# Slot attention with a mixture-of-experts layer: the gate products of the old slots in fp16 high and low parts, two small operations moved to ScalarE, and new orders on every engine

### Which function is being tuned?

```python
x = x + slot_attention(layernorm(x), ctx)        # x (32, 56, 128), ctx (32, 1500, 128), fp32
x = x + moe(layernorm(x))                        # 8 experts, top 2, 128 -> 512 -> 128, gelu

def slot_attention(slots, P):                    # slots (b, 56, 128), P (b, 1500, 128)
    Pn = rmsnorm(P, input_norm_w)
    k_proj, v_proj = Pn @ Wk.T, Pn @ Wv.T
    for _ in range(3):
        q_proj = rmsnorm(slots, slot_norm_w) @ Wq.T
        scores = einsum('bkd,bmd->bkm', q_proj, k_proj) * D ** -0.5
        attn = softmax(scores, axis=-2)
        attn = attn / (sum(attn, axis=-1, keepdims=True) + 1e-6)
        updates = einsum('bkm,bmd->bkd', attn, v_proj)
        slots = gru_cell(updates, slots)
    return slots

def gru_cell(x, h):
    gx, gh = x @ wih.T + bih, h @ whh.T + bhh    # three gates each: r, z, n
    r, z = sigmoid(xr + hr), sigmoid(xz + hz)
    n = tanh(xn + r * hn)
    return (1 - z) * n + z * h
```

### What does the change do?

The slots' gate weights are split once into fp16 high and low parts, multiplied by 64 (`slot_weights_hi`, `slot_weights_lo`), and the slots of each step too (`first_h_hi`, `first_h_lo` for the first four steps, `h_hi`, `h_lo` for the later eight). `gates_of_slots` then does 9 fp16 matmuls (3 gates, 3 products of parts) instead of 3 fp32 ones. The factor 64 is carried by the update weights, the halved bias and the scales of the three tanh calls. The gate z is made of its tanh by ScalarE (`z_of_tanh`) instead of by the first operation of GpSimd's `keep_slots`. The high part of the query is copied by ScalarE (`qk_hi`) from the fp32 query, instead of being multiplied again by VectorE. The lists of calls of TensorE, ScalarE, GpSimd and VectorE are in a new order throughout.

```diff
-CTX_UP, QK_UP, ATTN_UP, W_UP = 64.0, 64.0, 2.0 ** 15, 64.0
+CTX_UP, QK_UP, ATTN_UP, W_UP, GATE_UP = 64.0, 64.0, 2.0 ** 15, 64.0, 64.0
...
+        h16 = sb("h16", [128, 2, NB, SLOTS], F16)
+        wh16 = sb("wh16", [128, 2, 3 * D], F16)
...
+                pe.wait_ge(h16_ready, s + 1)
+                if s == 0:
+                    pe.wait_ge(wh_ready, 1)
                 for k, (part, cols) in enumerate(((0, GATE_R), (1, GATE_Z), (2, GATE_HN))):
-                    mm = pe.matmul(bank_of(s)[:, cols], wh_t[:, part * D:(part + 1) * D], h[:, s % NB, :],
-                                   start=(k == 0), stop=False, skip_group_check=True)
+                    for n, (wp, hp) in enumerate(PRODUCTS):
+                        mm = pe.matmul(bank_of(s)[:, cols], wh16[:, wp, part * D:(part + 1) * D], h16[:, hp, s % NB, :],
+                                       start=(k == 0 and n == 0), stop=False, skip_group_check=True)
                 mm.then_inc(ghn_mm, 1)
...
             turn_first_slots()
             query_key_product()
             first_queries()
-            value_gate_product()
             turn_ctx(0, HI)
             turn_ctx(0, LO)
+            value_gate_product()
+            spread_first_rstd()
             turn_ctx(1, HI)
-            spread_first_rstd()
             turn_ctx(1, LO)
             turn_ctx(2, HI)
             gates_of_slots(0)
             scores(0, 0)
+            scores(0, 1)
             turn_ctx(2, LO)
-            scores(0, 1)
             turn_ctx(3, HI)
             shift(0, 0)
             scores(1, 0)
+            turn_ctx(3, LO)
             shift(0, 1)
-            turn_ctx(3, LO)
             turn_ctx(4, HI)
-            gates_of_slots(1)
             scores(1, 1)
...
+            def slot_weights_hi():
+                act.wait_ge(gru_loaded, DMA)
+                nc.scalar.mul(wh16[:, HI, :], wh_t[:, :], GATE_UP).then_inc(wh_hi_ready, 1)
+
+            def first_h_hi():
+                act.wait_ge(first_h_ready, NB)
+                nc.scalar.copy(h16[:, HI], h[:, :, :]).then_inc(h16_hi_ready, NB)
+
+            def h_hi(s):
+                act.wait_ge(h_ready, s - NB + 1)
+                wait_reuse(act, ghn_mm, s - NB + 1)
+                nc.scalar.copy(h16[:, HI, s % NB, :], h[:, s % NB, :]).then_inc(h16_hi_ready, 1)
...
+            def qk_hi(s):
+                act.wait_ge(q32_ready, s + 1)
+                wait_reuse(act, scores_ready, halves_done(s - NB, 1))
+                nc.scalar.copy(qk[:, HI, s % NB, :], bank_of(s)[:, Q_COLS]).then_inc(qk_hi_ready, 1)
...
-                                     bias=half_rz[:, 1:2], scale=0.5).then_inc(gates_tanh, 1)
+                                     bias=half_rz[:, 1:2], scale=0.5 / GATE_UP).then_inc(gates_tanh, 1)
                 nc.scalar.activation(bank_of(s)[:, GATE_R], bank_of(s)[:, GATE_R], ACT.Tanh,
-                                     bias=half_rz[:, 0:1], scale=0.5).then_inc(gates_tanh, 1)
+                                     bias=half_rz[:, 0:1], scale=0.5 / GATE_UP).then_inc(gates_tanh, 1)
+
+            def z_of_tanh(s):
+                act.wait_ge(gates_tanh, 2 * s + 1)
+                wait_reuse(act, cand_scaled, s - 1)
+                wait_reuse(act, zh_ready, s - 1)
+                nc.scalar.activation(z_gate[:, s % 2, :], z_tanh[:, s % 2, :], ACT.Copy, bias=0.5, scale=0.5).then_inc(z_ready, 1)
 
             def candidate(s):
                 act.wait_ge(npre_ready, s + 1)
                 cand = bank_of(s)[:, GATE_XN]
-                nc.scalar.activation(cand, cand, ACT.Tanh, bias=vec[:, BIH_N:BIH_N + 1])\
+                nc.scalar.activation(cand, cand, ACT.Tanh, bias=vec[:, BIH_N:BIH_N + 1], scale=1.0 / GATE_UP)\
...
             root_ctx(0)
+            first_h_hi()
             root_ctx(1)
             copy_first_q()
             square_ctx(2)
             square_ctx(3)
             rows_hi(0)
+            root_batch(1)
+            slot_weights_hi()
+            square_ctx(4)
+            rows_hi(1)
+            square_ctx(5)
             copy_turned(0, HI)
-            root_batch(1)
-            rows_hi(1)
-            square_ctx(4)
+            rows_hi(2)
...
             square_h(6)
-            exponentials(4, 1)
+            weights_hi(5)
             attn_hi(4, 0)
-            halve_ghn(4)
-            weights_hi(5)
             copy_q(6)
             gate_tanh(3)
             attn_hi(4, 1)
             exponentials(5, 0)
+            z_of_tanh(3)
+            qk_hi(6)
             candidate(3)
+            h_hi(6)
+            weights_hi(6)
             halve_ghn(5)
             square_h(7)
             exponentials(5, 1)
+            weights_hi(7)
+            attn_hi(5, 0)
             copy_q(7)
-            attn_hi(5, 0)
-            exponentials(6, 0)
+            h_hi(7)
...
+            def first_h_lo():
+                pool.wait_ge(h16_hi_ready, NB)
+                nc.gpsimd.tensor_tensor(h16[:, LO], h[:, :, :], h16[:, HI], ALU.subtract).then_inc(h16_ready, NB)
+
+            def h_lo(s):
+                pool.wait_ge(h16_hi_ready, s + 1)
+                nc.gpsimd.tensor_tensor(h16[:, LO, s % NB, :], h[:, s % NB, :], h16[:, HI, s % NB, :], ALU.subtract)\
+                    .then_inc(h16_ready, 1)
...
-                pool.wait_ge(gates_tanh, 2 * s + 1)
-                wait_reuse(pool, cand_scaled, s - 1)
-                nc.gpsimd.tensor_scalar(z_gate[:, s % 2, :], z_tanh[:, s % 2, :], 0.5, 0.5, ALU.mult, ALU.add)\
-                    .then_inc(z_ready, 1)
                 pool.wait_ge(z_ready, s + 1)
                 wait_reuse(pool, h_ready, s - 1)
                 nc.gpsimd.tensor_tensor(zh[:, s % 2, :], z_gate[:, s % 2, :], h[:, s % NB, :], ALU.mult).then_inc(zh_ready, 1)
...
             rstd_rows(2, 0, 2)
-            clear_hidden()
             make_eps_rows()
+            first_h_lo()
             first_rstd_h()
...
             def normed_q(s):
                 q = bank_of(s)[:, Q_COLS]
                 dve.wait_ge(rstd_spread, s + 1)
-                wait_reuse(dve, scores_ready, halves_done(s - NB, 1))
-                nc.vector.tensor_tensor(qk[:, HI, s % NB, :], q_cols[:, s % NB, :], bank_of(s)[:, RSTD_COLS], ALU.mult)\
-                    .then_inc(qk_hi_ready, 1)
                 nc.vector.tensor_tensor(q, q_cols[:, s % NB, :], bank_of(s)[:, RSTD_COLS], ALU.mult).then_inc(q32_ready, 1)
...
+            def slot_weights_lo():
+                dve.wait_ge(wh_hi_ready, 1)
+                nc.vector.scalar_tensor_tensor(out=wh16[:, LO, :], in0=wh_t[:, :], scalar=GATE_UP,
+                                               in1=wh16[:, HI, :], op0=ALU.mult, op1=ALU.subtract).then_inc(wh_ready, 1)
...
-                nc.vector.tensor_scalar(half_bhn[:, :], vec[:, BHH_N:BHH_N + 1], 0.5, None, ALU.mult)
-                nc.vector.tensor_scalar(value_scale[:, :], vec[:, INPUT_W:INPUT_W + 1], D ** 0.5 / (CTX_UP * RSTD_UP), None, ALU.mult)
+                nc.vector.tensor_scalar(half_bhn[:, :], vec[:, BHH_N:BHH_N + 1], 0.5 * GATE_UP, None, ALU.mult)
+                nc.vector.tensor_scalar(value_scale[:, :], vec[:, INPUT_W:INPUT_W + 1], GATE_UP * D ** 0.5 / (CTX_UP * RSTD_UP), None, ALU.mult)
...
             half_constants()
             first_statistics()
-            scale_vectors()
             norm_first_slots()
             copy_first_slots()
+            scale_vectors()
             sum_squares(0)
             scale_query_key()
             sum_squares(1)
             refine_rstd(0)
             refine_rstd(1)
             scale_ctx(0)
+            scale_ctx(1)
             first_sums_of_squares()
             sum_squares(2)
             sum_squares(3)
-            scale_ctx(1)
             rows_lo(0)
             refine_batch(1)
+            slot_weights_lo()
+            copy_turned(0)
+            sum_squares(4)
             rows_lo(1)
-            sum_squares(4)
             sum_squares(5)
-            copy_turned(0)
             first_normed_q()
...
             qk_lo(5)
+            invert_denominators(4, 1)
             new_slots(2)
             invert_sums(3)
+            divide_update(3)
             divide(4, 0)
-            divide_update(3)
-            denominators(4, 1)
             sum_of_squares(6)
             maxima(5, 0)
-            invert_denominators(4, 1)
             divide(4, 1)
+            maxima(5, 1)
             reset_slots(3)
-            maxima(5, 1)
+            normed_q(6)
             before_candidate(3)
             denominators(5, 0)
-            normed_q(6)
+            qk_lo(6)
             scale_candidate(3)
             invert_denominators(5, 0)
-            qk_lo(6)
             new_slots(3)
             divide(5, 0)
             invert_sums(4)
+            divide_update(4)
...
```

More of the change, by code:

```diff
@@ L475, in _ @@
             turn_ctx(5, HI)
+            gates_of_slots(1)
+            scores(2, 0)
             shift(1, 1)
-            scores(2, 0)
             update_hi(0, 0)
+            shift(2, 0)
+            update_hi(0, 1)
```

(116 more changed lines are left out.)

350 lines of the change are left out of this document (178 added, 172 removed).

### Where does the old version spend its time?

How to read it: one execution, slowest core, us unless ns; L and a number is a source line. 1 busy time by engine, 2 the same in 40 slices (tenths; PEclk the granted TensorE clock), 3 DMA queues, 4 the chain that set the end, 5 groups by cost and what they waited for, 6 DMA issues and landing times.

```text
span 122.9 us, 5546 instructions; the slowest of 8 cores (120.0 to 122.9 us)
## 1 busy us (share of the span) xinstructions
PE 99.6 (81%) x1884; PEld 90.7 (74%) x1884; DVE 99.9 (81%) x328; ACT 84.2 (69%) x205; POOL 67.6 (55%) x106
## 2 busy tenths in 40 slices
PE   0018347397879999999999999999987996999992
PEld 0005126295768989999999999898887895999991
DVE  1337898889998888987999899898986678999792
ACT  3007866899999776558496776665867499778730
POOL 3220016482889788987888889886675612022000
PEclk9999999999999999999999999999999689999999
DMA  2799999998000000000000000000000000000000
GB/s 51 100 302 317 295 204 271 411 339 317 27 0 5 5 5 5 0 5 3 5 8 0 5 0 5 8 0 8 3 5 0 8 0 0 5 0 5 24 0 24
DMA packets 2268, 8.53 MB, mean 69 GB/s; under 512 B 384, under 2 KB 960, under 8 KB 1728
## 3 DMA queue, kind: packets, MB, share of 16 engines
q1 hardware_dynamic: 1952, 7.96, 21.9%
q10 hardware_dynamic: 288, 0.20, 0.8%
HBM read 8.05 MB, written 0.11 MB: 66 GB/s over the span
## 4 chain that ended last, share of the span: by engine, by line
PE 58%; DMA 13%; DVE 10%; issue 9%; ACT 5%; SPq 2%; POOL 1%; DVEq 1%; ACTq 0%; POOLq 0%
DMA ctx_raw<-ctx 13%; PE score_ps L340 9%; PE unit_ps L445 8%; PE score_ps L430 6%; PE unit_ps L371 6%; PE unit_ps L394 6%; PE unit_ps L359 5%; PE unit_ps L376 3%; PE score_ps L348 2%; PE unit_ps L383 2%; PE unit_ps L326 2%; PE unit_ps L320 2%; PE unit_ps L386 2%; PE unit_ps L277 2%; DVE ssq L1097 2%
## 5 line engine op out<-in xcount | busy, mean ns | idle before, releaser
L990 POOL TENSOR_TENSOR attn<-soft,attn 125x336 f16<-125x336 f32 x24 | 21.2, 884 | 4.0 <-ACT attn L712 3.7
L340 PE MATMUL score_ps<-qk,ctx_cols 128*128 128x56 f16 x432 | 15.2, 189 | 1.0 <-DVE soft L1188 0.4
L340 PEld LDWEIGHTS score_ps<-qk,ctx_cols 128*128 128x128 f16 x432 | 13.9, 98 | 1.9 <-issue 1.6
L959 POOL TENSOR_TENSOR ctx_raw<-ctx_raw,ctx_rstd 128x768 f32<-128x768 f32 x6 | 10.5, 1768 | 8.3 <-DVE ctx_rstd L1118 8.3
L277 PE MATMUL unit_ps<-ident,ctx_rows 128*128 128x128 f16 x96 | 9.6, 252 | 5.3 <-DVE ctx_rows L1129 2.2
L712 ACT CAST attn<-soft 125x336 f16<-125x336 f32 x24 | 11.2, 468 | 3.2 <-DVE soft L1188 3.2
L430 PE MATMUL score_ps<-ycols,w_t 128*128 128x112 f16 x192 | 12.4, 228 | 1.3 <-DVE hidden L1269 1.1
L1173 DVE TENSOR_REDUCE neg_top<-score_ps 125x6 bf16<-125x336 f32 x24 | 11.9, 500 | 1.0 <-PE score_ps L340 0.9
L277 PEld LDWEIGHTS unit_ps<-ident,ctx_rows 128*128 128x128 f16 x96 | 7.1, 113 | 7.6 <-issue 7.5
L1188 DVE SCALAR_TENSOR_TENSOR soft<-score_ps,rden 125x336 f32<-125x336 f32 x24 | 12.0, 502 | 0.8 <-DVE rden L1182 0.5
L430 PEld LDWEIGHTS score_ps<-ycols,w_t 128*128 128x128 f16 x192 | 11.4, 107 | 1.7 <-issue 1.5
(11 more groups left out here) (135 smaller groups left out, 263.1 us busy)
## 6 DMA issues: line engine op xcount, KB each, us to landing
w_raw<-w1t SPq DMA_DIRECT2D x2, 1024.0 KB, 18.3
w_raw<-w2t SPq DMA_DIRECT2D x2, 1024.0 KB, 22.8
ctx_raw<-ctx SPq DMA_DIRECT2D x2, 768.0 KB, 12.9
ctx_raw<-ctx SPq DMA_DIRECT2D x2, 384.0 KB, 7.8
ctx_raw<-ctx SPq DMA_DIRECT2D x1, 672.0 KB
gru_sb<-gru_wt SPq DMA_DIRECT2D x1, 384.0 KB, 11.6
qkv_sb<-wqkv ACTq DMA_DIRECT2D x1, 192.0 KB, 7.7
x_in<-x SPq DMA_DIRECT2D x1, 112.0 KB, 3.0
```

The source lines that it names most:

```text
L340: mm = pe.matmul(score_ps[:, 2 * (s % 2) + half, c * SLOTS:(c + 1) * SLOTS], ctx_cols[:, 2 * b + half, cp, c, :], qk[:, qp, b, :], start=( ...
L990: nc.gpsimd.tensor_tensor(attn[0:TP, s % ARING, LO, chunks_of(half)], soft[0:TP, s % SRING, chunks_of(half)], attn[0:TP, s % ARING, HI, ch ...
```

### What were the times without the change?

| | value |
|---|---|
| time, median of 3 runs | 123.12 us (122.91 to 123.74) |
| profiled execution, its own time | 124.44 us |
| its span on the slowest core | 122.9 us (120.0 to 122.9 us over the cores) |
| PE (TensorE) busy | 99.6 us, 81% |
| DVE (VectorE) busy | 99.9 us, 81% |
| ACT (ScalarE) busy | 84.2 us, 69% |
| POOL (GpSimd) busy | 67.6 us, 55% |
| chain that ended last, by engine | PE 58%, DMA 13%, DVE 10%, issue 9%, ACT 5% |

### What happened to the run time?

The kernel needs nearly the same time, 0.48% less.

The kernel after took 122.86 us (median of 20 runs, 122.12 to 123.90) and the one before 123.15 us (20 runs, 122.55 to 124.08). The ratio is 0.9952, with a 95% interval of 0.9928 to 0.9975. By this ratio the change brought 0.6 us (the two medians lie 0.3 us apart); 2.1 us were forecast. Slow executions, most of them with cores at a low clock for long, are left out of the comparisons here, so that of two of the experiments only one execution remains (the others of these two took 129.5 to 133.4 us).

What follows compares the result with a forecast made beforehand. The prediction took TensorE to set the pace of the steps, with VectorE close behind. Its terms, -3.2 for the products, +0.6 for the start and +0.5 for new waits, gave -2.1 us: 121.0 us, between 118.9 and 123.0 us.

Steps and rivals of the forecast that it cites:

- TensorE is full, so its saving in seven steps is on the path, 3.2 us: Steps, 50 to 80 us: TensorE sets the pace; fp16 gate products save 0.45 us in each of about seven steps.
- a mere aid: Eight steps: VectorE loses one 210 ns operation each, 1.7 us, which keeps it from becoming the limit at once.
- its seven: The about seven of twelve steps whose products are issued while TensorE is full, 0.45 us less each.
- The start: 20 to 35 us, VectorE and ScalarE over 90% busy: slot-weight split and first slots' part go there, 0.6 us charged.
- The split of the weights: At 20 to 35 us: three quarters of 692 ns on VectorE and as much on ScalarE.
- The new waits: In the steps: 0.5 us charged; ScalarE's small operations share one list with the exponentials, and the query's chain gains a hand-over.
- The rival that was named: Steps: loaded ScalarE delays exponentials and high parts, saving lost with the costlier start, 124.2 us; no chance of its own.

### Why was the prediction wrong: TensorE looked full, but its time did not set the pace of a full turn?

The prediction gave 121.0 us (118.9 to 123.0) and 67% to a gain of over 1%. The kernel took 122.86 us for 123.15 us before, ratio 0.9952 (0.9928 to 0.9975): inside the range, faster as forecast, but by 0.5% for 1.7%. In the stages below, a step is the work on one of the four batches in one of three iterations; "the turn" runs from the new slots of step 3 to those of step 7, one step for each batch.

**The step that failed: "TensorE is full, so its saving in seven steps is on the path, 3.2 us".** The size of one saving was right: 0.69 us for six fp32 passes became 0.23 us for nine fp16 matmuls. But in the turn this is worth nothing. With the fp32 products put back into the new kernel, and nothing else, the turn took 20.28 us; without them 20.29 us. The same 20.3 us hold four such products, 1.8 us more of TensorE work. In the new orders without the two moves to ScalarE it is the same: 20.73 us with the fp32 products, 20.81 us with fp16. With the fp16 products alone in the old orders (1.4 us less TensorE work in the turn, but the slots' splits added on ScalarE and GpSimd) the turn took 21.2 us, for 20.87 us before. And the turn got shorter by 0.45 us, 20.73 to 20.28 us, when the two moves were made and TensorE kept its fp32 products (the fp16 parts of the slots were made too, unused): so TensorE's work had not been what made it 20.7 us long.

What misled was the busy time of the matmuls, 20.82 of 20.87 us in the turn before the change. Matmuls overlap: one is shown for some 187 ns while the next follows 26 ns behind, so short gaps are covered by what is still shown of the last one. The weight loads of TensorE were busy 19.47 of the 20.87 us, 93%. By the Trainium skill, "Perfetto Trace Analysis", section "Identifying the Most-Contended Engine", matmul busy time is not a good measure of TensorE's headroom, and the busy share of LDWEIGHTS is to be used instead, together with the share of peak arithmetic (MFU). The trace agrees, with 93% beside 100%; but 93% was also more than VectorE's 91% (19.07 us), so the rows of one kernel alone did not settle which engine leads, and a test with the work put back did.

**What the shorter turn came from.** The turn did become 0.6 us shorter, 20.87 to 20.29 us. Most of that is the part which the prediction counted as a mere aid, the moves to ScalarE; the new orders alone gave 0.14 us. With z back on GpSimd and the query's high part back on VectorE, and the fp16 products kept, the turn took 20.81 us, VectorE 18.14 us busy for 17.64. The same kernel lost 1.7 us more from the new slots of step 0 to those of step 3 (15.88 for 14.22 us) and took 126.05 us in all. The two moves were put back together; which of them it is was not separated, nor whether the moves count by themselves or because the new orders were made for them.

**Where TensorE's saving did count.** Putting the fp32 products back cost 1.9 us between the second sum of squares and the last expert: 0.35 us up to the new slots of step 0, 1.3 us from there to those of step 3, and 0.26 us behind the turn. From step 0 to step 3 three products are issued, 1.4 us of TensorE time, so there nearly all of it was on the path, although TensorE looked no fuller there than in the turn (100% by matmuls, 94% by weight loads before the change). It isn't a matter of the context either: before the change the last of it is turned at 42.4 us, ahead of the new slots of step 0 at 44.4 us. Of the seven products of steps 3 to 9, issued from 46.7 to 81.2 us before the change, three lie in this stage and three in the turn; the prediction took its seven alike. This is the price in the new orders, though. In the old orders the same stage gained only 0.48 us.

**The start** was priced at 0.6 us and cost 0.30 us (19.10 to 19.40 us up to the first exponential). The split of the weights took 559 ns on VectorE, nearly what had been counted for it; not all of it can have been on the path.

**The new waits** were priced at 0.5 us; the measured 0.44 us lie in one place, from the new slots of step 7 to those of step 9, 10.32 to 10.76 us. That the size fits is luck, as the reason given was another: the prediction blamed ScalarE's list. ScalarE relieved by 3.3 us left 10.64 us, GpSimd relieved of 2.4 us in just that stage 10.76, VectorE relieved by 4.1 us over the kernel 10.90. All kernels with the new orders took 10.6 to 11.1 us there, the old operations in the new orders 11.08 us, and both the old kernel and the fp16 products in the old orders 10.0 to 10.3 us. So this loss goes with the new orders, which the prediction had not read at all; which call in them makes it was not separated.

**The new orders** had no term in the prediction. With all operations as before they made the kernel slower, 127.91 us in one execution: 17.1 us from step 0 to step 3 for 14.77, on the cores whose clock didn't fall, and 11.08 us behind the turn for 10.32. Over the whole stretch, from the second sum of squares to the last expert, they cost about 2.5 us (111.2 us on the core whose clock fell least, 108.65 before). In them the fp16 products and the moves each bring over 1 us between step 0 and step 3, and only both together pass the kernel before.

**The rival that was named**, ScalarE's added work giving the saving back, is refuted: with 20 of its 28 new operations taken away again the kernel was slower, 126.05 us, and with ScalarE's roundings to fp16 cut from 11.2 to 7.9 us it was no faster.

**The sum:** +0.3 for the start, -0.1 up to the first new slots, -0.55 in the round from step 0 to step 3, -0.6 in the turn from step 3 to step 7, +0.4 behind it, give -0.6 us. The main cause of the small gain: the products' 5.4 us were taken from an engine that did not hold the turn, where 1.8 us of them were worth nothing; the 1.9 us that they were worth in the new orders, and what the two moves brought there, went for the most part into what these orders cost by themselves, of which 0.4 us are left behind the turn.

**What stays open** is what sets the turn's 20.3 us. With VectorE's sums cut by a third it took 20.23 us, with ScalarE's roundings cut by 30% 20.24, with the row norm's power (in each batch's loop) cut from 546 to 183 ns 20.34, with TensorE loaded by 1.8 us more 20.28; the cores of the new kernel differ by 0.4 us among themselves. In the kernel before, VectorE's sums cut by a third gave 20.72 for 20.87 us. No single relief shortened it, neither did that of the one link. With the fp32 products put back all cores took 20.28 us alike, with TensorE's weight loads 93% busy, so TensorE may just fill that turn while something else takes as long without it. Four lists in fixed order, each engine 79 to 97% busy in that turn, hold one another: that these lists and their waits are what remains is argued from the reliefs that failed, not shown.

### What carries over to other kernels?

Before time of an engine is counted as time of the kernel, ask what would happen if it had more work: here one run with the work put back showed that a busy share of 99% hid slack. Do so stage by stage: two stages that looked equally full gave back 1.3 of 1.4 us and nothing of 1.8 us. Where several engines with fixed lists were all about 80% busy or more, the lists were worth as much as the operations: the same orders with other operations, or the same operations in other orders, cost 2 to 5 us here. If operations and orders change together, run the four combinations; they show which part brought what. Compare traces of a kernel whose start depends on loads by stages from a landmark behind the loads; the spans here differed by 1.7 us and the work by 0.6 us.

### What did the runs show of the hardware?

TensorE's granted clock fell to half, 1.2 GHz, for stretches of 3.4 us or twice that, on some cores at one time and others at another. Apart from the last 3 us of a span, this came in the trace before the change on four cores at about 95 us; after the change on five cores at about 25 us, in the loading phase, and on three at 88 to 95 us. Core 5, before and then after (PE busy is the first figure behind the length, the clock the third from the end):

```profile
90.00:96.10 6.10, 4.87 (x102) 4.25 (x97) 4.64 (x16) 3.94 (x10) 3.28 (x7) 1.00 0.01 4
96.10:99.50 3.40, 3.34 (x37) 3.28 (x37) 2.08 (x11) 2.20 (x8) 2.15 (x3) 0.50 0.02 5
99.50:103.00 3.50, 3.44 (x65) 3.26 (x63) 2.44 (x12) 3.49 (x8) 0.00 (x0) 1.00 0.00 0
```

```profile
20.00:26.00 6.00, 4.07 (x50) 3.09 (x48) 5.48 (x13) 6.00 (x12) 4.18 (x3) 1.00 1.04 394
26.00:29.40 3.40, 3.00 (x42) 2.62 (x43) 3.40 (x6) 3.35 (x7) 2.40 (x2) 0.50 0.87 311
29.40:33.00 3.60, 2.66 (x52) 1.96 (x50) 3.28 (x12) 3.59 (x9) 2.37 (x2) 1.00 0.13 52
```

Over 20 runs of the kernel after, the mean granted clock of a core was 0.984 and its mean span 120.21 us; over 12 runs of the kernel before 0.993 and 120.65 us. The cores with a clock of 0.993 and above had a mean span of 119.66 us after (14 of 160) and 120.39 us before (52 of 96). Such cores thus differ by 0.7 us, all cores by 0.4 us, which looks as if the lower clock had taken some 0.3 us of the gain. The two traces don't bear this out. After the change all eight cores took 19.4 us from the second sum of squares to the first exponential, the five with a fall there as well as the three without. The late fall costs: behind the new slots of step 9 the kernel took 29.8 us on cores at full clock and 30.1 to 30.3 us on the four with a fall before the change, 29.9 us and 30.2 to 30.7 us on three after it. So whether the clock took part of the gain stays open; no run here held the clock fixed. The Trainium skill states in "TensorE: Matmul & The Clock Gate", section "What's actually happening", that the gate's state follows how busy the array has been. The rows above fit this, with TensorE busy 4.07 of 6.00 us and 4.87 of 6.10 us before the two falls, and no fall in the turn, where it was busy 20.82 of 20.87 us. But with the old operations in the new orders the clock fell at 50.7 us after 6.06 of 6.70 us busy, so the busy time that the profile shows doesn't tell when a fall comes.
